# Three attention output projections in split float32r, and an opening by single tiles

## The edit

For sequences 0 to 2, ScalarE copies z from PSUM to a staging buffer, GpSimd rounds it to float32r (`z_hi`) and subtracts to get `z_lo`; W_o is split likewise in steps 5 and 6. The projection runs at the end of step 1 with W_o stationary and 512 tokens moving, in one go; its result has features on the partitions, so ScalarE copies it out and TensorE transposes it back at the end of step 2. VectorE adds all four tiles at once in step 3. The split buffers lie over `zT`, the FFN weights and `x0T`, so the second FFN's first weights are loaded only after the third projection. In the opening, the first tile of sequences 0 and 2 is loaded, normalised and taken through expert 0's hidden product before the other six tiles. In steps 0 and 1 some of VectorE's work changes place, GpSimd's last divisions are in another order, and one head's transposes wait for six divisions instead of seven.

```diff
-                for s in range(4 * half, 4 * half + 4):
+                for s in ((0, 1, 2, 3), (4, 6, 5, 7))[half]:
...
+            def split_wo(half):
...
+                pool.tensor_copy(flat[1], flat[0]).then_inc(wo_cast, 1)
+                pool.wait_ge(wo_cast, half + 1)
+                pool.tensor_tensor(flat[2], flat[0], flat[1], ALU.subtract).then_inc(wo_ready, 1)
+
+            def split_z(b, p):
...
+                pool.wait_ge(z_ready, g + 1)
+                pool.tensor_copy(z_hi[:, p, :], z_staged(g)).then_inc(z_cast, 1)
+                pool.wait_ge(z_cast, g + 1)
+                pool.tensor_tensor(z_lo[:, p, :], z_staged(g), z_hi[:, p, :], ALU.subtract).then_inc(z_split, 1)
...
                 divide(g, p, 0)
                 divide(g, p, 1)
+                if 2 <= g < SPLIT + 2:
+                    split_z(*before(b, p, 2))
+                if g in (5, 6):
+                    split_wo(g - 5)
...
+            def out_proj_split(b):
+
+                for p in range(NP):
+                    pe.wait_ge(z_split, b * NP + p + 1)
+                    for n, (w, z) in enumerate(((wo_hi, z_hi), (wo_lo, z_hi), (wo_hi, z_lo))):
+                        ins = pe.matmul(ZT[:], w[:, p, :], z[:, p, :], start=(p + n == 0), stop=(p == NP - 1 and n == 2))
+                ins.then_inc(out_full, 1)
...
-                if b >= 1 and p in (1, 2):
-                    pe.wait_ge(z_ready, b * NP + p - 1)
-                    out_proj(b - 1, (0, 1) if p == 1 else (2, 3), ZT).then_inc(out_full, 1)
+                if b >= 1 and p == 1:
+                    pe.wait_ge(wo_ready, 2)
+                    out_proj_split(b - 1)
+                if b >= 1 and p == 2:
+                    pe.wait_ge(out_read, b)
+                    pe.wait_ge(z_ready, g - 1)
+                    transpose_tiles(ZT, lambda t: out_T[:, t * P:(t + 1) * P]).then_inc(out_back, 1)
...
+            def first_expert():
 
                 for j in range(2):
...
+                    ins = pe.transpose(N_BANK[0][:, j * P:(j + 1) * P], x_norm2[:, 2 * j * TB, :], ident[:])
+                ins.then_inc(first_nT_full, 1)
...
+                pe.matmul(pair_view(N_BANK[0]), wattn[:], first_pair(xT), start=True, stop=True).then_inc(first_attn_full, 1)
+                rest_transposes(x_norm2, REST_N_BANK[0], 0, normed_twice, 2).then_inc(nT_full, 1)
+                pe.wait_ge(xattn_ready, 2)
+                hidden(0, 0)
+                rest_transposes(x_norm2, REST_N_BANK[1], 2, normed_twice, TB + 1).then_inc(nT_full, 1)
+                rest_dense(0)
+                rest_transposes(x_norm, REST_X0_BANK[0], 0, normed_once, 2).then_inc(x0T_full, 1)
+                rest_transposes(x_norm, REST_X0_BANK[1], 2, normed_once, TB + 1).then_inc(x0T_full, 1)
+                rest_dense(1)
+                output(0, 0)
...
+            def opening():
+
+                rest = range(1, TB)
+                dve.wait_ge(x_first_in, 16)
+                first_stats(range(1), 0)
+                first_stats(rest, 2)
+                dve.wait_ge(rstd_ready, 1)
+                for n in range(2):
+                    scale_tile(x_norm2, n, 2 * n, 0, TB, normed_twice)
...
```

More of the change, by code:

```diff
@@ L92, in norm_of, with scaled @@
         return NORMS.index((phase, b))
-    def scaled(n, which):
-        return (2 * (1 - which) + n + 1) if n < 2 else n + 3
+    def scaled(n):
+        return n + 2
     def once_before(n):
@@ L166, in macaron_kernel @@
         probT = sb("probT", [P, 2, 2, HW])
-        zT = sb("zT", [P, ZSLOTS, S])
+        with ExitStack() as overlay:
+            zT = overlay.enter_context(nc.sbuf_tensor("zT", [P, NP, S], F32))
+            w1_sb = overlay.enter_context(nc.sbuf_tensor("w1_sb", [P, NW, DFF], F32))
+            w2_sb = overlay.enter_context(nc.sbuf_tensor("w2_sb", [P, NW, FC, D], F32))
+            x0T = overlay.enter_context(nc.sbuf_tensor("x0T", [P, B, S], F32))
+        z_hi = sb("z_hi", [P, NP, S], F32R)
+        z_lo = sb("z_lo", [P, NP, S], F32R)
+        wo_hi = sb("wo_hi", [P, NP, D], F32R)
+        wo_lo = sb("wo_lo", [P, NP, D], F32R)
         wproj = probT[:].rearrange("p a b c -> p (a b c)")[:, 0:3 * H * DH].rearrange("p (i c) -> p i c", i=3)
@@ L174, in macaron_kernel, with z_staged @@
         yT = x_norm[:].rearrange("p (b t) d -> p b (t d)", b=B)
+        out_T = xT[:, 0, :]
+        def z_staged(g):
+            return yT[:, 1 + 2 * (g % 2), :]
         neg_max = sb("neg_max", [P, 2, CPP])
@@ L207, in macaron_kernel @@
         x0T_ready = sem("x0T_ready")
-        x0T_first = sem("x0T_first")
+        x_first_in = sem("x_first_in")
+        first_nT_full = sem("first_nT_full")
+        first_nT_ready = sem("first_nT_ready")
+        first_x0T_full = sem("first_x0T_full")
+        first_x0T_ready = sem("first_x0T_ready")
+        first_attn_full = sem("first_attn_full")
         attn_full = sem("attn_full")
@@ L246, in macaron_kernel @@
         z_ready = sem("z_ready")
+        z_cast = sem("z_cast")
+        z_split = sem("z_split")
+        wo_cast = sem("wo_cast")
+        wo_ready = sem("wo_ready")
+        out_read = sem("out_read")
+        out_back = sem("out_back")
         MISC = banks[0]
@@ L266, in macaron_kernel, with first_pair, pair_view @@
         out_dram = out.rearrange("b (t p) d -> p (b t) d", p=P)
+        FIRST = slice(0, P)
+        REST = slice(P, S)
+        REST_X0_BANK = [banks[2], banks[7]]
+        REST_N_BANK = [banks[3], banks[4]]
+        def first_pair(x):
+            return x[:, 0:3:2, FIRST]
+        def pair_view(bank):
+            return bank[:, 0:2 * P].rearrange("p (m t) -> p m t", m=2)
         def expert_tiles(x, e):
@@ L307, in load_x @@
                 sp.dma_start(x_res[:, b * TB:(b + 1) * TB, :], x_dram[:, b * TB:(b + 1) * TB, :]).then_inc(x_in[b], 16)
-            load_x(0)
-            load_x(2)
+            sp.dma_start(expert_tiles(x_res, 0), expert_tiles(x_dram, 0)).then_inc(x_first_in, 16)
+            for b in (0, 2):
+                rest = slice(b * TB + 1, (b + 1) * TB)
+                sp.dma_start(x_res[:, rest, :], x_dram[:, rest, :]).then_inc(x_in[b], 16)
             load_rows(sp, 5, 9)
@@ L345, in _ @@
             stage_x(0)
-            for e in range(NW):
-                load_expert(1, e)
             for b in range(1, B):
@@ L352, in _ @@
                 stage_x(b)
-            for e in range(NW, E):
+            sp.wait_ge(out_full, B - 1)
+            for e in range(E):
                 load_expert(1, e)
@@ L379, in rstd @@
                 power(n, slice(TB, 2 * TB) if NORMS[n][0] == 1 else slice(0, 2 * TB))
[L381 to L384, removed]
+            for count, cols, width in ((1, slice(0, 2 * TB, TB), 2), (2, slice(TB + 1, 2 * TB), TB - 1),
+                                       (2, slice(1, TB), TB - 1)):
+                pool.wait_ge(var_ready, count)
+                pool.tensor_tensor(st_rstd[:, 0:2, cols], st_var[:, 0:2, cols],
+                                   half_pow[:, 0:2 * width].rearrange("p (a b) -> p a b", a=2),
+                                   ALU.pow).then_inc(rstd_ready, 1)
             for n in range(2, 4):
@@ L423, in divide @@
                                        ALU.mult).then_inc(prob_ready, 1)
+            def split_wo(half):
+                if half == 0:
+                    pool.wait_ge(wo_in, 16)
+                cols = slice(half * 512, half * 512 + 512)
+                flat = [x[:].rearrange("p j d -> p (j d)")[:, cols] for x in (wo, wo_hi, wo_lo)]
+                pool.tensor_copy(flat[1], flat[0]).then_inc(wo_cast, 1)
+                pool.wait_ge(wo_cast, half + 1)
+                pool.tensor_tensor(flat[2], flat[0], flat[1], ALU.subtract).then_inc(wo_ready, 1)
+            def split_z(b, p):
+                g = b * NP + p
+                if g == 0:
+                    pool.wait_ge(resid_last, 2)
+                pool.wait_ge(z_ready, g + 1)
+                pool.tensor_copy(z_hi[:, p, :], z_staged(g)).then_inc(z_cast, 1)
+                pool.wait_ge(z_cast, g + 1)
+                pool.tensor_tensor(z_lo[:, p, :], z_staged(g), z_hi[:, p, :], ALU.subtract).then_inc(z_split, 1)
             def step(b, p):
@@ L453, in ffn, with hidden @@
             def ffn(f):
-                def hidden(e):
+                def hidden(e, chunks=range(FC)):
                     par = e % 2
-                    for c in range(FC):
+                    for c in chunks:
                         if c % 2 == 0:
@@ L474, in finish, with rest_affine @@
                     act.activation(o_sb[e % 2], o_sb[e % 2], ACT.Gelu).then_inc(o_ready, 1)
+                def first_expert():
+                    act.wait_ge(first_nT_full, 1)
+                    act.activation(first_pair(xT), pair_view(N_BANK[0]), ACT.Identity,
+                                   scale=consts[:, C_LNG:C_LNG + 1], bias=consts[:, C_LNB:C_LNB + 1]
+                                   ).then_inc(first_nT_ready, 1)
+                    act.wait_ge(first_x0T_full, 1)
```

(138 more changed lines are left out.)

20 lines of the change are left out of this document (7 added, 13 removed).

## What the kernel has to compute

```python
x = x + 0.5 * ffn(layernorm(x))
x = x + attention(layernorm(x))
x = x + 0.5 * ffn(layernorm(x))

def attention(resid):                      # 16 heads of 64
    x = layernorm(resid) * ln_w + ln_b
    q, k, v = x @ W_q + b_q, x @ W_k + b_k, x @ W_v + b_v
    pattern = softmax(causal(q @ k.T * 64 ** -0.5))
    z = pattern @ v
    return einsum('bqhe,hed->bqd', z, W_o) + b_o

def ffn(x):                                # 8 experts, 256 tokens each
    xa = layernorm(x, ln_g, ln_b) @ attn_w + attn_b + x
    h = gelu(xa_e @ w1[e] + b1[e])
    return gelu((h @ w2[e] + b2[e]) @ next_w + next_b)
```

## The kernel as it stood

| | before |
|---|---|
| median of three runs | 414.27 us |
| profiled execution, its time and its span | 414.65 us, 412.2 us |
| TensorE busy | 400.6 us (97%) |
| VectorE busy | 304.6 us (74%) |
| ScalarE busy | 294.4 us (71%) |
| GpSimd busy | 216.3 us (52%) |
| share of the chain that ended last: TensorE, VectorE, ScalarE | 89%, 6%, 4% |

### One profiled run, no edit

The page is one execution under the profiler, slowest core; times in us unless marked ns, Lnnn a source line. Parts: engine busy times, 40 slices in busy tenths (PEclk is TensorE's granted clock), DMA queues, the critical chain, the costliest instruction groups (busy, mean ns, idle before and its releaser), DMA issues.

```text
span 412.2 us, 8378 instructions
## 1 busy us (share of the span) xinstructions
PE 400.6 (97%) x2907; PEld 311.9 (76%) x2907; DVE 304.6 (74%) x1032; ACT 294.4 (71%) x820; POOL 216.3 (52%) x305
## 2 busy tenths in 40 slices
PE   7999989999999999999999999999999999999995
PEld 6788866777776877777778877777777776679884
DVE  6759688989988578998786587887676998554322
ACT  2556698888878676788885588887775879824463
POOL 5377257776776553855653456666542866511000
PEclk9999999999999999999999999999999999999999
DMA  7980610001000000100000001000000000001511
GB/s 232 253 283 27 206 51 2 2 0 54 0 2 2 0 3 2 51 2 2 2 2 2 2 1 52 1 2 2 1 2 2 1 2 2 0 2 51 160 53 46
DMA packets 24291, 16.03 MB, mean 39 GB/s; under 512 B 7165, under 2 KB 21050, under 8 KB 24250
## 3 DMA queue, kind: packets, MB, share of 16 engines
q1 hardware_dynamic: 24096, 15.43, 13.2%
q10 hardware_dynamic: 154, 0.07, 0.1%
HBM read 12.35 MB, written 1.05 MB: 33 GB/s over the span
## 4 chain that ended last, share of the span: by engine, by line
PE 89%; DVE 6%; ACT 4%; issue 0%; POOL 0%; POOLq 0%; ACTq 0%
PE bank L1075 16%; PE bank L1059 15%; PE bank L1046 14%; PE bank L1084 7%; PE bank L948 7%; PE bank L959 7%; PE bank L886 6%; PE bank L888 5%; PE bank L887 5%; ACT prob L534 3%; PE bank L934 2%; DVE prob L771 2%; PE bank L974 2%; PE bank L906 2%; PE bank L1163 1%; DVE probT L787 1%
## 5 line engine op out<-in xcount | busy, mean ns | idle before, releaser
L422 POOL TENSOR_TENSOR prob<-prob,row_rec 128x128 f32<-128x128 f32 (+3 forms) x256 | 177.2, 724 | 118.2 <-DVE row_rec L778 118.0
L534 ACT ACTIVATE prob<-prob,neg_max 128x128 f32<-128x128 f32 (+3 forms) x256 | 140.2, 549 | 50.7 <-DVE neg_max L771 50.5
L771 DVE CUSTOM_DVE_ANT_0 prob<-bank,mask 128x128 f32<-128x128 f32 (+3 forms) x256 | 109.3, 483 | 11.5 <-PE bank L1046 11.1
L1059 PE MATMUL bank<-ident,prob 128*128 128x128 f32 x640 | 85.7, 273 | 1.0 <-DVE neg_max L771 0.5
L1059 PEld LDWEIGHTS bank<-ident,prob 128*128 128x128 f32 x640 | 74.9, 141 | 14.4 <-DVE neg_max L771 1.4
L1075 PE MATMUL bank<-probT,v_sb 128*64 128x256 f32 (+3 forms) x512 | 76.0, 439 | 0.0
L787 DVE COPY probT<-bank 128x512 f32<-128x512 f32 (+1 forms) x96 | 56.4, 595 | 22.4 <-PE bank L1059 20.2
L1075 PEld LDWEIGHTS bank<-probT,v_sb 128*64 128x64 f32 x512 | 33.9, 136 | 42.8 <-issue 38.2
L544 ACT COPY probT<-bank 128x512 f32<-128x512 f32 (+1 forms) x96 | 48.5, 510 | 13.8 <-PE bank L1059 11.7
L534 ACT ACTIVATION_READ_ACCUMULATOR prob<-prob,neg_max 128x1 f32 x256 | 47.8, 187 | 0.0
L1046 PE MATMUL bank<-k_hi,q_lo 64*128 64x128 f32 (+3 forms) x256 | 45.2, 346 | 2.5 <-DVE q_lo L694 2.1
(11 more groups left out here) (74 smaller groups left out, 572.1 us busy)
## 6 DMA issues: line engine op xcount, KB each, us to landing
w_sb<-in_L_ffn_w SPq DMA_DIRECT2D x32, 256.0 KB, 4.2
x_res<-in_L_attn_resid_stream SPq DMA_DIRECT2D x4, 256.0 KB, 3.5
xcur_hi<-xT_hi SPq DMA_DIRECT2D x4, 256.0 KB, 2.3
xcur_lo<-xT_lo SPq DMA_DIRECT2D x4, 256.0 KB, 2.4
out_x<-x_res SPq DMA_DIRECT2D x8, 128.0 KB, 2.0
probT<-in_L_attn_W_q SPq DMA_DIRECT2D x1, 512.0 KB, 7.4
probT<-in_L_attn_W_k SPq DMA_DIRECT2D x1, 512.0 KB, 10.1
probT<-in_L_attn_W_v SPq DMA_DIRECT2D x1, 512.0 KB, 8.2
```

Source lines behind the costliest of these rows:

```text
L422: pool.tensor_tensor(chunk, chunk, row_rec[:, p % 2, s:s + 1].broadcast_to([P, P * (qi + 1)]), ALU.mult).then_inc(prob_ready, 1)
L534: act.activation(chunk, chunk, ACT.Exp, bias=neg_max[:, p % 2, s:s + 1], scale=-1.0, accum_out=row_sum[:, p % 2, s:s + 1]).then_inc(exp_do ...
L771: dve.tensor_tensor_reduce(prob[:, p % 2, h, Q_AT[qi]:Q_AT[qi] + w], src, mask[:, S - w:S], -SCALE, BIG, ALU.add, ALU.min, neg_max[:, p % ...
L1059: ins = pe.transpose(bank[:, at + (qi - key) * P:at + (qi - key + 1) * P], prob[:, p % 2, h, Q_AT[qi] + key * P:Q_AT[qi] + (key + 1) * P], ...
```

## Measured

The kernel now needs 0.62% less time.

The kernel takes 411.89 us (median of five runs, 411.79 to 412.44) where the kernel before took 414.32 us beside it: 2.4 us less, a ratio of 0.9938 with a 95% interval of 0.9921 to 0.9955. The predicted time was 408.1 us with a range of 405.3 to 411.8 us, so it is faster, as forecast, but by 2.4 instead of 6.2 us, and just outside the range. The profiled execution took 411.79 us, its span is 409.8 us (412.2 before).

A forecast was written before the change was run, and what follows sets the result against it. Attention steps were taken to cost what TensorE's matmuls cost. 414.27 less 3.9 (projections), 2.5 (opening) and 0.3 (entry), plus 0.5 (GpSimd falling behind), gave 408.1 us, range 405.3 to 411.8.

The forecast's parts named there:

- The projection: Output projections of sequences 0 to 2: 6.0 instead of about 7.3 us, 1.3 us less per sequence, 3.9 us for three.
- off the path: Attention: GpSimd's splitting, 2.2 us per z, fits 3.7 us idle a step; only steps 5 and 6 may lose 0.5 us.
- The strongest way to slower: Attention: splitting delays GpSimd's divides or slows VectorE; 24 steps wait 0.4 us each, 9.6 us, giving 417.7 us; slower 0.08.
- The opening: Before attention: two single tiles let expert 0 start near 9 to 10 us instead of 13.07 us; 2.5 us gained.
- expert 1 can start near 14 us, with expert 0's output already done: Opening: despite six tiles still passing VectorE, expert 1 starts near 14 us rather than about 15, expert 0's output done.
- The entry: First steps of attention: the reordered work gives perhaps 0.3 us.

## Looking back

### Why the prediction was right in its direction and wrong in its size

The main cause of the measured 2.4 us: the three output projections became 1.22 to 1.23 us cheaper each, 3.7 us together, the opening gave 0.4 to 0.9 us and the first steps of attention 0.86 us; and GpSimd's splitting took 3.25 us of that back in three steps of attention, by holding up VectorE. With the split of z taken off GpSimd (and the small part of z left out of the result), and that of W_o a step later, the kernel took 409.03 us and those three steps were as long as before the change.

- **The projection was right.** The prediction took 24 products at 0.23 us and four transposes for 6.0 us instead of about 7.3 us, 1.3 us per sequence. Measured: 5.48 and 0.44 us instead of 7.14 us, and 1.22 us off the two steps, so all of it reached the end. The Trainium skill, "FP8 and Floating Point Precision", under "TensorE Precision Notes", says that true float32 takes four passes through the array. The trace agrees, if a float32r product takes one: a float32 product of 128 columns took 0.223 us (64 records, 32 products, in 7.14 us), a float32r product of 512 columns 0.228 us (24 in 5.48 us), four times the columns in the same time.

- **GpSimd "off the path" failed.** It cost the most, 3.25 us where 0.5 us was allowed. The prediction compared the 2.2 us of splitting per z with 3.7 us of idle time per step and allowed 0.5 us for steps 5 and 6. The size of the work was right (0.61 and 1.28 us, 1.9 us per z) and the idle time was there; but idle time in a step does not say what stands behind the new work in the queue. The 1 us power for a norm stood behind 1.9 us of split z and 1.9 us of split W_o, its reader VectorE waited 1.99 us, and the small parts of keys and queries (`k_lo` and `q_lo`), which VectorE makes behind that, and the next step's scores came 2.1 us later; in another step the split of z alone cost 0.61 us so. In a third step the split pushed GpSimd's divisions back by 0.54 us, and a VectorE subtraction that gets through only when the division under way is over came 0.54 us later. The prediction saw the power close by as a load of GpSimd, not as a thing that another engine waits for. With the power put ahead of the splits and the split of W_o a step later the kernel took 409.78 us instead of 411.89 us, with the same instructions.

- **The strongest way to slower named the right pair of engines and the wrong steps.** It had splitting delay the divisions or slow VectorE in all 24 steps, 0.4 us each. In 21 of those steps the length did not change for it. The VectorE work that became slower in the steps that lost time reads its operands from SBUF: the subtraction of two SBUF tensors took 1.55 instead of 1.01 us (0.54 us in one step), and four normalisations took 2.87 instead of 1.60 us in the run in which they fell beside the splitting (the power ahead of it). The Trainium skill, "GPSIMD Engine Reference", section "8. Key points", says that GpSimd shares its SBUF interfaces with VectorE and contends with instructions that have two SBUF inputs or run in a 2-port mode; for the first kind the trace agrees, 0.76 to 1.55 us for the same subtraction. Whether the normalisations run in such a mode no run here shows.

- **The opening was oversized.** The first tile of two sequences was to go ahead of the other six. Expert 0's start was forecast rightly (9 to 10 us, measured 9.47), and 2.5 us of the 3.6 us were counted as gain. The step that failed is "expert 1 can start near 14 us, with expert 0's output already done": TensorE itself was the limit. The transposes and dense products of the other six tiles, 2.3 us, only moved from ahead of expert 0 to behind it; expert 1 started at 15.49 us. With the old opening put back the kernel took 412.72 us, 0.8 us more; by the average start of attention in all profiles it is 0.4 us.

- **The entry** (VectorE's work in the first two steps of attention in another order, and GpSimd's last divisions too) was put at 0.3 us and gave 0.86 us in step 1, 9.68 to 8.82 us, since TensorE no longer waits there for VectorE's maxima: its pauses in that step fell from 1.21 us (0.49, 0.24 and 0.48) to 0.43 us. The new order of divisions that came with it made the slow subtraction slower, 1.55 instead of 0.76 us: with the opening and the entry both put back the kernel took 412.71 us, no more than the 412.72 us with the opening alone put back.

The sum misses by 3.8 us: about 1.7 us too much from the opening, 2.75 us too little for GpSimd, and smaller terms the other way.

### What to carry to other kernels

Before work is moved to an idle engine, list what stands behind it in that engine's queue and who waits for it; a 1 us operation with a waiting reader goes ahead of the bulk work, and a one-time job goes into a step that has no such operation. Idle time per step is room for the work, not a promise that nothing waits. And in an opening, count what the busiest engine must still do: starting its main work 3.6 us earlier gained less than 1 us here, because the rest of its work only changed places.

### What the runs showed of the hardware

VectorE's time for one and the same operation depends on what GpSimd does beside it, by more than we had counted with. A 128x512 subtraction of two SBUF tensors took 0.76, 1.01 or 1.55 us in one step, and 1.01 to 1.29 us in another, where the step that followed took 14.83 us with 1.01 us and 15.03 to 15.09 us with 1.15 to 1.29 us. Four 128x128 normalisations took 1.60 us beside divisions and a pause of GpSimd, 1.92 us beside divisions without a pause, and 2.87 us beside the splitting.

The single instructions in the traces show that the two engines take turns here, a whole operation at a time. In all eight kernels and both steps the subtraction ended 0.59 to 0.60 us after the division that was under way at its start was over, so its time is set by how much of that division was left: 0.17 us in the shortest case, 0.97 us in the longest. The division behind it took 1.27 to 1.29 us or 1.48 to 1.49 us, where others of the same sizes took 0.83 and 1.04 us. A normalisation took 0.33 to 0.35 us while GpSimd was idle, 0.65 us beside a whole division of 0.61 us, and 1.44 us beside a subtraction of 1.29 us; beside GpSimd's work it ended 0.08 to 0.11 us after one of GpSimd's operations did. So what counted was how long a single GpSimd operation is and when VectorE comes to it, and not how busy GpSimd is over a step. That an operation cut into shorter ones would hold VectorE up less was not tried.
